# Six transformer layers and an expert layer: the layer loop written out, a shared order of parts in DRAM, and row loads moved

## The edit

Three things, and their small change. The loop over layers is gone: all 50 slots are written out, waits are on constants, and the 288 small GpSimd operations (`pool_fence`) that stood ahead of its DMAs are left out. The parts of q and k lie in DRAM four to a tensor, (0, 0, 1, 2) for q and (2, 1, 0, 0) for k, and the two loads read overlapping stretches of three; before, six were written. The last makes the first rows (0, 0, 1) against (1, 0, 0) and the second (0, 1, 2) against (2, 1, 0). The hf 1 loads of job k are issued in slot k, after a wait for the attention's last broadcast rows, where they were issued at the end of slot k-1. The loads of the feed-forward weights go from slot 2 of a layer to slots 3 and 4.

```diff
-Q_PARTS = (0, 0, 1, 0, 1, 2)
-K_PARTS = (0, 1, 0, 2, 1, 0)
+PART_ORDER = ((0, 0, 1, 2), (2, 1, 0, 0))
+FIRST_AT, SECOND_AT = (0, 1), (1, 0)
+NPROD = 6
...
-def run_slots(eng, place, head0, slot):
+def run_slots(head0, slot):
     head0()
-    slot(0, p2=False, p1=True, tail=False, head=True)
-    slot(1, p2=True, p1=True, tail=False, head=True)
-    with eng.Fori(0, NL - 1) as layer:
-        place.layer = layer
-        for k in range(2, 2 + NJ):
-            slot(k, p2=True, p1=True, tail=True, head=True)
-    place.layer = NL - 2
-    for k in range(2 + NJ, 2 * NJ):
-        slot(k, p2=True, p1=True, tail=True, head=k + 1 < 2 * NJ)
...
+    for k in range(JOBS + 2):
+        slot(k, p2=1 <= k <= JOBS, p1=k < JOBS, tail=k >= 2, head=k + 1 < JOBS)
...
         def wait_filled(eng, k, what, c):
-            eng.wait_ge(s_full, place.at(number[(k, what, c)] + 1, CHUNKS_PER_LAYER))
+            eng.wait_ge(s_full, number[(k, what, c)] + 1)
...
             def write_part(j, w, part):
-                order = (Q_PARTS, K_PARTS)[w]
+                order = PART_ORDER[w]
...
-                for r in range(NPROD):
+                for r in range(len(order)):
                     if order[r] == part:
                         src = low if part == 2 else parts[w][:, part, :, :]
                         sp.dma_start(bounce[w][r]..., src[:, :, :]).then_inc(s_bounce[w], 16)
...
-                                     bounce[w][0:NPROD // 2]...
+                                     bounce[w][FIRST_AT[w]:FIRST_AT[w] + NPROD // 2]...
...
-                                     bounce[w][NPROD // 2:NPROD]...
+                                     bounce[w][SECOND_AT[w]:SECOND_AT[w] + NPROD // 2]...
...
             def slot(k, p2, p1, tail, head):
                 if tail:
                     write_sums(k - 2, 3)
-                if k % NJ == 2 and p1:
-                    sp.wait_ge(s_full, side_done)
-                    load_cross_ffn(k)
                 if head and is_cross(k + 1):
...
+                if tail and p1:
+                    sp.wait_ge(s_aload, 64 * (k - 1))
+                if k and p1:
+                    load_first(k, 1)
+                    load_second(k, 1)
+                if k % NJ == 2 and p1:
+                    sp.wait_ge(s_full, side_done)
+                    load_cross(k)
+                if k % NJ in (3, 4) and p1:
+                    load_ffn(k, k % NJ - 3)
...
                 if p2:
                     write_sums(k - 1, 1)
                     write_sums(k - 1, 2)
-                if head:
-                    load_first(k + 1, 1)
-                    load_second(k + 1, 1)
...
-            def waited():
-                if fences[0]:
-                    pool.wait_ge(s_fence, place.at(fences[0], 48))
-                fences[0] += 1
-                nc.gpsimd.tensor_tensor(pool_fence[:, :], eps[:, :], eps[:, :], ALU.add).then_inc(s_fence, 1)
```

More of the change, by code:

```diff
@@ L350, in layers @@
         fence_at = sb("fence_at", [P, 1])
-        pool_fence = sb("pool_fence", [P, 1])
         sums = [nc.dram_tensor(f"value_sums{i}", (H, 32, S), F32, kind="Internal").ap() for i in range(2)]
         inverse = [nc.dram_tensor(f"inverse{i}", (H, S), F32, kind="Internal").ap() for i in range(2)]
-        bounce = [nc.dram_tensor(f"bounce{i}", (NPROD, D, S), BF16, kind="Internal").ap() for i in range(2)]
+        bounce = [nc.dram_tensor(f"bounce{i}", (len(PART_ORDER[i]), D, S), BF16, kind="Internal").ap() for i in range(2)]
         psum = lambda name, n: ctx.enter_context(nc.psum_tensor(name, [P, n, 512], F32))
@@ L430, in slot_chunks @@
         def slot_chunks(k):
-            p2, p1 = 1 <= k <= 2 * NJ, k < 2 * NJ
-            tail, head = k >= 2, k + 1 < 2 * NJ
+            p2, p1 = 1 <= k <= JOBS, k < JOBS
+            tail, head = k >= 2, k + 1 < JOBS
             places = places_of(k)
@@ L463, in layers @@
         number, start = {}, {}
-        for k in range(-1, 2 * NJ + 2):
+        for k in range(-1, JOBS + 2):
             start[k] = len(number)
@@ L468, in layers, with wait_filled, wait_read @@
                     number[(k, *name)] = len(number)
-        assert start[2 + NJ] - start[2] == CHUNKS_PER_LAYER
-        def wait_filled(eng, place, k, what, c):
-            eng.wait_ge(s_full, place.at(number[(k, what, c)] + 1, CHUNKS_PER_LAYER))
-        def wait_read(eng, place, k, what, c):
-            eng.wait_ge(s_read, place.at(number[(k, what, c)] + 1, CHUNKS_PER_LAYER))
+        def wait_filled(eng, k, what, c):
+            eng.wait_ge(s_full, number[(k, what, c)] + 1)
+        def wait_read(eng, k, what, c):
+            eng.wait_ge(s_read, number[(k, what, c)] + 1)
         def cross_before(j):
@@ L481, in norm_index, with wait_sums, norms @@
         def norm_index(k, what):
[L483 to L489, removed]
+            return min(k + 1, JOBS) + (what == "LT" and k + 1 < JOBS) + cross_before(k - 2)
+        def wait_sums(eng, j):
+            eng.wait_ge(s_sums[j % 2], 64 * (j // 2 + 1))
+        def norms(k, what, add=0):
+            return norm_index(k, what) + add
         def norm_row(k, what):
@@ L501, in _ @@
         def _(sp):
-            place = Place()
             def at_layer(name, k):
-                layer = place.layer + k // NJ
-                ap = a[name]
-                return ap[bass.ds(layer, 1)] if not isinstance(layer, int) else ap[layer:layer + 1]
+                return a[name][k // NJ:k // NJ + 1]
             def load_self(k):
@@ L535, in write_part @@
-                sp.wait_ge((s_hi, s_mid, s_low)[part], place.jobs(j, 2) + w + 1)
-                for r in range(NPROD):
+                        sp.wait_ge(s_first[hf], FIRST_DMAS * j)
+                        sp.wait_ge(s_second[hf], SECOND_DMAS * j)
+                sp.wait_ge((s_hi, s_mid, s_low)[part], 2 * j + w + 1)
+                for r in range(len(order)):
                     if order[r] == part:
@@ L543, in load_first @@
                 if j >= 2:
-                    sp.wait_ge(s_p2full, place.jobs(j - 2, 64) + 32 * (hf + 1))
+                    sp.wait_ge(s_p2full, 64 * (j - 2) + 32 * (hf + 1))
                 row = j % NJ
@@ L572, in write_and_load @@
                 for w in range(2):
-                    sp.wait_ge(s_bounce[w], place.jobs(j + 1, PART_DMAS))
+                    sp.wait_ge(s_bounce[w], PART_DMAS * (j + 1))
                 load_first(j, 0)
@@ L591, in slot @@
             def slot(k, p2, p1, tail, head):
-                side_done = place.at(start[k], CHUNKS_PER_LAYER)
+                side_done = start[k]
                 for g in NORM_WEIGHTS.get(k, {}):
@@ L599, in slot @@
                     write_sums(k - 2, 3)
+                if head and is_cross(k + 1):
+                    wait_filled(sp, k, "HV", 1)
+                    b = (k + 1) % B
+                    sp.dma_start(ctxT[:, :, :], a["ctxT"].rearrange("(k p) n -> p k n", p=P)[:, :, b * S:(b + 1) * S]).then_inc(s_ctx, 16)
+                if tail and p1:
[3 more added lines that the diff above has]
+                    load_second(k, 1)
                 if k % NJ == 2 and p1:
                     sp.wait_ge(s_full, side_done)
-                    load_cross_ffn(k)
[L604 to L609, removed]
+                    load_cross(k)
+                if k % NJ in (3, 4) and p1:
+                    load_ffn(k, k % NJ - 3)
+                if k % NJ == 6 and k + NJ < JOBS:
                     sp.wait_ge(s_full, side_done)
@@ L628, in slot @@
                     sp.dma_start(acc[T:T + CAP, :], a["empty"][:, 0:D]).then_inc(s_pad, 16)
-            run_slots(sp, place, head0, slot)
+            run_slots(head0, slot)
         @blk.gpsimd
         def _(pool):
-            place = Place()
-            fences = [0]
             def split(k, j, w):
-                done = place.jobs(j, 2) + w
-                wait_read(pool, place, k, ("HQ", "HK")[w], 1)
+                done = 2 * j + w
+                wait_read(pool, k, ("HQ", "HK")[w], 1)
                 if j or w:
@@ L663, in shift_rows @@
             def shift_rows(k, j, hf):
-                wait_read(pool, place, k, "M", hf)
-                waited()
+                wait_read(pool, k, "M", hf)
                 for e in range(2):
@@ L714, in slot @@
                     shift_rows(k, k, 0)
-            run_slots(pool, place, head0, slot)
+            run_slots(head0, slot)
         @blk.tensor
         def _(pe):
-            place = Place()
             def begin(k, what, c):
@@ L726, in begin @@
                 if n >= 1:
-                    pe.wait_ge(s_read, place.at(n, CHUNKS_PER_LAYER))
+                    pe.wait_ge(s_read, n)
                 return side[:, 0, :]
@@ L752, in side_work @@
                     if c == 0:
-                        pe.wait_ge(s_anorm, place.jobs(k - 1, 2))
+                        pe.wait_ge(s_anorm, 2 * (k - 1))
                     w = wcross if is_cross(k - 2) else wself
@@ L757, in side_work @@
                     if c == 0:
```

(84 more changed lines are left out.)

90 lines of the change are left out of this document (35 added, 55 removed).

## The computation

```python
x = x + xcond(layernorm(x), cond, ctx)          # x: 4 x 512 x 256, f32
x = x + experts(layernorm(x))                   # 8 experts, top 2, capacity 640

def xcond(x, emb, ctx):                         # NL = 6 layers, 16 heads of 16
    for i in range(6):
        xn = adaln(x, emb, n1_w[i], n1_b[i])
        q, k, v = split(xn @ qkv_w[i].T)
        x = x + attn(rope(q), rope(k), v) @ so_w[i].T          # self-attention
        xn = adaln(x, emb, n2_w[i], n2_b[i])
        q, k, v = xn @ cq_w[i].T, ctx @ ck_w[i].T, ctx @ cv_w[i].T
        x = x + attn(rope(q), rope(k), v) @ co_w[i].T          # cross-attention
        xn = adaln(x, emb, n3_w[i], n3_b[i])
        x = x + gelu(xn @ f1_w[i].T + f1_b[i]) @ f2_w[i].T + f2_b[i]   # DFF = 1024
    return x
# attn: softmax(q k^T / 4) v over 512 keys, masks all open here
```

## Where the time went without the edit

| what | value |
|---|---|
| time, median of 3 | 4334.48 us (4331.78 to 4341.4) |
| profiled execution, its time and span | 4337.09 us, 4335.3 us |
| busy: TensorE matmul, VectorE, ScalarE, GpSimd | 88%, 66%, 58%, 26% |
| granted TensorE clock, mean | 0.966 |
| bounce<-parts, bounce<-low: DMAs, KB each, us to landing | 480 and 96, 256, 2.5 and 2.1 |
| qstack<-bounce, kstack<-bounce: DMAs, us to landing | 384 each, 6.1 and 6.6 |
| nT<-inverse (reciprocals come back), us to landing | 3.8 |
| slot to slot, short, inside the loop / written out | 63.1 us / 62.8 us |
| slot to slot, long, one layer inside the loop | 102.80, 95.69, 98.32, 98.95 us |

### Profiler output for the unedited kernel

One profiled execution on the slowest core, in us unless ns is written; L12 is line 12 of the kernel. 1 busy time (PEld: TensorE's weight loads), 2 busy tenths in 40 slices (PEclk: granted clock), 3 DMA queues, 4 the chain that ended last, 5 costly groups with the idle time before them and its releaser, 6 DMA issues. The chain is left out here.

```text
span 4335.3 us, 66534 instructions
## 1 busy us (share of the span) xinstructions
PE 3833.6 (88%) x19478; PEld 1695.2 (39%) x19478; DVE 2841.1 (66%) x4476; ACT 2498.6 (58%) x4206; POOL 1148.4 (26%) x1280
## 2 busy tenths in 40 slices
PE   3899899899899899899999899999999999897558
PEld 1233344433344433344433344433344433343446
DVE  6788766688666688766688766588766688751411
ACT  1577655577655567655567655567655577654112
POOL 3233222232222232322232322232322232301043
PEclk8999999999999999999999999999999999999779
DMA  5655534445533355433356443456443366521235
GB/s 160 157 153 145 131 80 94 107 137 145 131 81 91 97 145 141 132 90 82 93 150 148 125 95 82 94 145 153 123 99 80 91 171 154 132 54 46 68 103 112
DMA packets 334220, 500.30 MB, mean 115 GB/s; under 512 B 53705, under 2 KB 242257, under 8 KB 333521
## 3 DMA queue, kind: packets, MB, share of 16 engines
q1 hardware_dynamic: 289680, 430.95, 39.0%
q0 software_dynamic: 44160, 64.73, 6.3%
HBM read 278.54 MB, written 222.58 MB: 116 GB/s over the span
## 5 line engine op out<-in xcount | busy, mean ns | idle before, releaser
L908 ACT ACTIVATE prob<-ps 128x512 f32<-128x512 f32 x3072 | 1751.3, 595 | 1249.8 <-PE ps L832 1246.9
L1070 DVE TENSOR_REDUCE negmax<-ps 128x2 f32<-128x1024 f32 x1536 | 1814.8, 1217 | 362.4 <-PE ps L859 332.5
L832 PE MATMUL ps<-qstack,kstack 114*128 114x512 bf16 x3072 | 1144.6, 390 | 118.0 <-ACT prob L908 99.0
L845 PE MATMUL psv<-prob,v 128*32 128x512 f32 x6144 | 826.7, 610 | 0.0
L832 PEld LDWEIGHTS ps<-qstack,kstack 114*128 114x128 bf16 x3072 | 273.9, 97 | 1269.3 <-ACT prob L908 935.7
L859 PE MATMUL ps<-kstack,qstack 49*128 49x512 bf16 x3072 | 487.8, 387 | 78.7 <-DVE negmax L1070 53.3
L677 POOL TENSOR_TENSOR pool_fence<-eps 128x1 f32<-128x1 f32 x288 | 55.2, 192 | 1688.0 <-ACT mrow L975 1026.5
L807 PE MATMUL side<-nT,wf 128*128 128x256 f32 x1536 | 375.0, 387 | 31.9 <-ACT mrow L975 18.3
L1106 DVE TENSOR_SCALAR hT<-side,f1b 128x256 f32<-128x256 f32 x384 | 167.5, 478 | 295.6 <-PE side L807 295.5
L818 PE MATMUL side<-wf,hT 128*128 128x256 f32 x1536 | 350.1, 381 | 3.5 <-DVE x L1113 1.8
L807 PEld LDWEIGHTS side<-nT,wf 128*128 128x128 f32 x1536 | 285.4, 191 | 88.2 <-ACT mrow L975 22.3
(11 more groups left out here) (170 smaller groups left out, 3626.8 us busy)
## 6 DMA issues: line engine op xcount, KB each, us to landing
bounce<-parts SPq DMA_DIRECT2D x480, 256.0 KB, 2.5
qstack<-bounce SPq DMA_DIRECT2D x384, 192.0 KB, 6.1
kstack<-bounce SPq DMA_DIRECT2D x384, 192.0 KB, 6.6
value_sums<-osum SPq DMA_DIRECT2D x192, 256.0 KB, 6.5
bounce<-low SPq DMA_DIRECT2D x96, 256.0 KB, 2.1
hT<-value_sums POOLq DMA_DIRECT2D x96, 256.0 KB, 4.8
nT<-inverse POOLq DMA_DIRECT2D x96, 256.0 KB, 3.8
ctxT<-in_ctxT SPq DMA_DIRECT2D x24, 512.0 KB, 5.3
```

Source lines behind the costliest of these rows:

```text
L832: nc.tensor.matmul(ps2[:, n % RING2, :], kk[0:ROWS, h, kt * P:(kt + 1) * P], q[0:ROWS, h, :], start=True, stop=True).then_inc(s_p2full, 1)
L845: mm = nc.tensor.matmul(psv[32 * i:32 * i + 32, 0, :], v[j % 2][:, kt, (HD + 1) * h:(HD + 1) * h + 32], prob[:, 4 * (u % 2) + i, :], start ...
L908: nc.scalar.activation(prob[:, 4 * (u % 2) + i, :], ps2[:, n % RING2, :], ACT.Exp, scale=HD ** -0.5).then_inc(s_prob, 1)
L1070: nc.vector.tensor_reduce(out_at, ps1[:, 2 * (n % 2):2 * (n % 2) + 2, :], AX, ALU.max, negate=True).then_inc(s_p1free, 1)
```

## On the chip

The kernel now needs 2.4% less time.

The kernel after takes 4233.01 us (4225.45 to 4236.34, four runs) against 4333.92 us: 100.9 us less, ratio 0.9762, 95% interval 0.9744 to 0.978.

A forecast was written before the change was run, and what follows sets the result against it. The prediction took TensorE to set the pace inside the layers and counted what the change takes off its path: 30 + 3 + 15 + 20 - 12 = 56 us less, 4278 us, range 4240 to 4315.

The forecast's parts named there:

- The back-edge: First slot of each loop pass: VectorE's stand, with TensorE waiting for the maxima, goes; four slots at 7.4 us, 29.6 us.
- entering the loop: Slot 1, which took 66.4 us: entry into the layer loop cost another 3 us or so, which would go.
- Register waits: Waits on constants instead of registers: 0.3 us over 15 short slots, 0.5 us over 20 long ones, about 15 us.
- The attention's chain: Long slots: moved hf 1 loads no longer crowd value sums and denominators; 20 of TensorE's 36.8 us wait taken off.
- The loads late in short slots: Short slots: first-row loads land at 3686 to 3688 us, wanted about 3686.5; 0.5 us on each of 24, 12 us lost.
- The forecast way to a slower kernel: Loads landing 4 us late cost 24 short slots 96 us, about 4362 us; slower by over 0.2% had chance 0.05.
- The saved writes: Bounce writes, six to four a tensor, are not on TensorE's path: counted as nothing.
- Writing out: Layer loop removed: the terms of 30 us (back-edge), 3 us (loop entry) and 15 us (waits on constants).
- the moved loads at a net 8 us: Second-half row loads behind the chain: 20 us gained in long slots, less 12 us for late loads in short ones.

## Looking back

### Why the prediction was right in direction and wrong in size

Forecast were 56 us less, measured were 101. The main cause of the 101 us is two parts of the change that share a piece: the layer loop written out, and the row loads of the second half of the heads moved behind the attention's chain. Written out alone, the slots took 64.9 us off (4265.4 against 4330.3 us); moved alone, behind the attention's chain, the row loads took 55.6 us off (4274.7 us); the two together and nothing else gave 4233.0 us, the time of the whole change. The sum of the two, 120.5, is 20 too much, because the stall at the loop's back-edge goes with either: the four back-edge slots took 69.6 us, 64.1 with the loads moved, 62.8 written out, 5.5 x 4 = 22 us that both claim. By their slot times the two share some 10 us more in the other long slots (32 us with the slots written out alone, 8 us with the loads moved alone, 29 us in the whole change); one profiled execution of each kernel is too little to say that for certain.

- **The back-edge, forecast 30 us, and 3 us for entering the loop: right in the main.** The four slots gave 27.2 us, and they gave it with the slots written out alone; entering the loop gave 0.9 us, not 3 (slot 1 took 65.5 us instead of 66.4). The cause is not the jump by itself: with the loop kept and the row loads moved, VectorE's stand fell from 23.2 to 11.7 us. The likely reading is that the instructions behind the jump come late while ten row loads are in flight. In the 14 us around the jump into slot 18 an instruction packet took 0.67 us beside the row loads and 0.39 us without them, and with the slots written out there was none in that queue; that VectorE waited for these very packets, the trace does not show. TensorE then stood 3.1 us, and the granted clock was 0.69 in the 5.5 us that followed VectorE's restart. The Trainium skill, Runtime: NRT & Kernel Launch, Instruction fetch mechanics, has it that a taken branch out of the prefetched pages forces a DMA fetch before execution goes on; these instruction packets and the halved stand agree with it.

- **Register waits, forecast 15 us: mis-sized.** Short slots gave 0.33 us each, as read off. The step that failed is the scaling of that number to long slots, 0.5 us each: the kernel with its slots written out alone had its long slots about 2 us shorter, 40 us over 20 of them. Some 15 of the 40 us are TensorE's wait for the normalised attention (next point); to what the rest belongs is open, as no run changed the register waits alone. Short slots are a poor gauge: with the row loads right behind the value sums, which made long slots 6 to 8 us longer than in the kernel after, they still ran at 62.8 us.

- **The attention's chain, forecast 20 us for the moved loads: the step that failed most.** It was read off TensorE's wait for the normalised attention, 36.8 us in 20 long slots. What went of that wait, 16 us, went with the loop: 21.4 us were left with the slots written out alone, 32.7 us with the loads moved alone, 21.0 us in the kernel after. In the loop GpSimd took 0.42 to 0.46 us from its small operation to the DMA behind it in three of the chain's four steps, 0.13 us where written out, near 1 us a slot. What the loads really cost stood in another row of the waits, TensorE behind VectorE's maxima, 53.3 us, which was not used: in slot 14 the value sums landed 9.3 us after issue instead of 2.3, VectorE stood at its reciprocal in each of the six first long slots (32.6 of its 47.5 us; the rest is the tail's and stayed), and TensorE stood up to 5.25 us at a time with it, 27 of the 53.3 us, followed by a low clock. Moving the loads alone brought that row to 15.6 us and the first long slot of a layer from 102.0 to 96.8 us. The prediction named the crowding of the denominators, but priced only the last link of the chain.

- **The loads late in short slots, charged at 12 us: they cost nothing.** Once written out, short slots took 62.8 us with the loads moved or not, but for those that also load the feed-forward weights in the kernel after with its row loads put back (67.4 and 65.4 us at most); with the loop kept, moving the loads took them from 63.1 to 63.3 us, 2 us in all. In slot 45 of the kernel after, a short one, the last of the first-row loads was issued at 3584.6 us and TensorE began the work that wants them at 3591.0 without a wait: some 6.4 us, where the loads land in 5.7 to 6.3 us (medians of the run). They are just in time. The forecast had them land between 3686 and 3688 us for a want at 3686.5; the step that failed is when the chain ends: the broadcast of the reciprocals was issued 11.1 us before the last k projection ended (3578.3 and 3589.3 us), where it was 9.5 us in the kernel before, and the first row load followed 3.3 us later, not 3.8. The forecast was read from a late slot, too: counted from the slot's start, this issue began at 19.6 us in slot 45 of the kernel before, at 18.4 us in most short slots of its loop and at 17.9 us in the kernel after. The forecast way to a slower kernel, 24 short slots that wait 4 us, hung on the same step and did not occur.

- **The saved writes, forecast nothing: right.** With six parts written again the kernel took 4226.1 us against 4233.0, no difference.

- **The sum.** Writing out was forecast at 48 us and gave 65; the moved loads at a net 8 us and gave 56 alone, some 36 on top of the writing out. Of the 28 us that were missing there, 12 were the charge for late loads and 16 what the chain gave beyond the forecast 20.

The strongest evidence that it is the whole chain which must be clear: with the row loads issued right behind the value sums instead of behind the chain the kernel took 4374.5 us, 0.7% slower than the kernel before beside it (4350.0 us): the 32 KB write of the reciprocals took 5.3 us instead of 1.8, the values' load 8.4 instead of 4.9, and TensorE waited 134 us for the normalised attention instead of 21. The Trainium skill, DMA: Bandwidth & Descriptors, Issuing engines are not separate DMA queues, says that DMAs started by ScalarE, SyncE or GpSimd all run on the same 16 DMA engines and interleave; these runs agree, the slowed transfers being GpSimd's and the loads SyncE's.

Open are the small GpSimd operations and the new place of the feed-forward weights, neither tried alone; since the kernel without both changes, its slots written out and its row loads moved, took 4233.0 us, they are worth little here.

### What to carry to other kernels

Where bulk loads have slack and a chain of small, dependent DMAs has none, try the bulk behind the chain's end: here that took 4233.0 us, behind its first link 4374.5 us, and ahead of it 4280.9 us. When pricing such a chain, add up every engine's wait along it (here VectorE's at the reciprocal and TensorE's behind it), since VectorE, which takes its work in program order, held up maxima that have nothing to do with the chain. And when two parts of a change remove the same stall, their single gains do not add; slot-by-slot times show which piece they share.

### What the runs showed of the hardware that was not expected

- VectorE's stand at a loop's back-edge depended on data loads of another engine: 5.8 us each with ten row loads in flight, 2.9 us each without (23.2 and 11.7 us in four).
- Stalls of TensorE cost more than they lasted. In the four back-edge slots its stands behind the maxima fell from 16 to 4 us when the row loads were moved, and the slots got 22 us shorter: the granted clock was 0.95 over them with the long stalls and 1.00 with the short ones. The first long slot of the second layer, slot 14, with its stall of 5.25 us, took 102.8 us against 94.3 after, for the same work; with the slots written out alone it still took 101.2, so the loop is only 1.6 of the 8.5 us.
- The time of a 32 KB write from SBUF to DRAM tripled, 1.8 to 5.3 us in the median, beside ten loads of rows; it took 2.4 us in the kernel before, where these loads were issued ahead of the chain.
